# A transformer block with 32 routed experts on one core: first batch loaded ahead, expert pipeline re-ordered, output tiles gathered in four buffers

## The edit

It touches both ends of the kernel and the pipeline of the blocks.

- Front: batch 0 is loaded right after `cT`, batch 1 after all of `wmod`; each has statistics of its own. The modulation of the second layer norm is multiplied and copied after the first keys and values.
- Blocks: on PE the order of a step is turn rows r, turn the product of r-3, up of r-1, down of r-3 (before: rows r, up r-1, product r-2, down r-3). PE and DVE load the numbers of eight experts at the start of a turn instead of one in each step. ACT's order changes likewise, with the copy of the result one step later.
- Output tiles: four buffers instead of two (the new two over the row buffers and `sh`, in one tensor `late`); both loads of a turn are issued at its second block (before: fourth and seventh) and wait for the buffer's sum in the batch before. Four of the last eight tiles are loaded once their rows are scattered, ahead of the last scatter, and summed on DVE; four are left for the end.
- The last batch's routing is chosen before its shared product, and the second table of blocks is turned at block 27 instead of 29.

```diff
             sp.dma_start(cT_s[:], pieces(cT)).then_inc(c_loaded, 16)
+            load_x(0).then_inc(x_loaded[0], 16)
             sp.dma_start(wmod_s[:, :, 0:2 * D], pieces(wmod)[:, :, 0:2 * D]).then_inc(wmod_first, 16)
-            for b in range(2):
-                sp.dma_start(xs[:, NT * b:NT * (b + 1), :], ...).then_inc(x_loaded[b], 16)
             sp.dma_start(wT_s, pieces(wT)).then_inc(w_loaded, 16)
             sp.dma_start(wmod_s[:, :, 2 * D:], pieces(wmod)[:, :, 2 * D:]).then_inc(wmod_rest, 16)
+            load_x(1).then_inc(x_loaded[1], 16)
...
-            statistics(0, [0, 1])
+            dve.wait_ge(x_loaded[0], 16)
+            statistics(0, [0])
             turned_modulation(0)
+            dve.wait_ge(x_loaded[1], 16)
+            sum_ahead(1)
+            statistics(1, [1], at=NT)
...
-        LEFT = NT * SUMMED
+        LEFT = NT * (SUMMED + 1)
-        yt_early = [shared[:], ga_all[:, 2:8, :].rearrange("p b d -> p (b d)")]
+        yt_early = [shared[:], ga_all[:, 2:8, :].rearrange("p b d -> p (b d)"), late[:, 0:ROWS_OF],
+                    late[:, ROWS_OF:2 * ROWS_OF]]
...
             def load_tile(b, half, k):
-                if k not in (3, 6):
+                if k != 1:
                     return
-                j = (3, 6).index(k)
-                if j == 0:
-                    for n in range(XG):
-                        sp.wait_ge(y_scattered[n], 16 * (HALF_TURNS * b + half + FIRST_SUM - 2))
-                        apart(sp)
-                sp.wait_ge(tile_free[j], HALF_TURNS * b + half + 1)
-                apart(sp)
-                sp.dma_start(yt_early[j], outputs_of(NT * b + TILES * half + j)).then_inc(tile_loaded[j], 16)
+                for n in range(XG):
+                    sp.wait_ge(y_scattered[n], 16 * (HALF_TURNS * b + half + FIRST_SUM - 2))
+                    apart(sp)
+                for j in range(TILES * half, TILES * (half + 1)):
+                    sp.wait_ge(tile_summed, NT * b + j + 1)
+                    apart(sp)
+                    sp.dma_start(yt_early[j], outputs_of(NT * b + j)).then_inc(tile_loaded[j], 16)
...
+            for n in range(XG):
+                sp.wait_ge(y_scattered[n], 16 * (done_by(SUMMED) // XG))
+            for j in range(NT):
+                sp.wait_ge(tile_summed, NT * SUMMED + j + 1)
+                sp.dma_start(yt_early[j], outputs_of(NT * SUMMED + j)).then_inc(tile_loaded[j], 16)
...
+            def experts_of_turn(q):
+                if not (isinstance(q, int) and q == 0):
+                    for j in range(DEEP):
+                        pe.reg_mov(turn_ago[j], expert_reg[XG - DEEP + j])
+                if not (isinstance(q, int) and q == BLOCKS // XG):
+                    pe.reg_load(expert_reg, expert_row[0:1, bass.ds(q * XG, XG)])
...
-            run_blocks(pe, [turn_rows, up, load_expert, turn_hidden, down], [0, 1, 0, 2, 3], HEAD,
+            run_blocks(pe, [turn_rows, turn_hidden, up, down], [0, 3, 1, 3], HEAD, experts_of_turn,
                        later=lambda: pe.wait_ge(table_loaded, 2))
...
-            run_blocks(act, [copy_rows, silu, copy_hidden, copy_out], [0, 1, 2, 3], 1, in_turn=store_sums)
+            run_blocks(act, [copy_out, copy_rows, copy_hidden, silu], [4, 0, 3, 1], 1, in_turn=store_sums)
...
-            run_blocks(dve, [load_expert, read_dest, hidden], [1, 1, 1], HEAD, later=second_table_there,
-                       between=last_batch, in_turn=sum_tiles)
+            run_blocks(dve, [read_dest, hidden], [0, 0], HEAD, experts_of_turn, second_table_there, last_batch, sum_tiles)
+
+            for step in (halve, pair_up, finish, gate_tile, add_tile):
+                for j in range(NT):
+                    step(SUMMED, j)
```

More of the change, by code:

```diff
@@ L24 @@
 XG = 8
-YT = 8
 PE_ROWS = 4
@@ L50, in build_adaln_block @@
     HEAD, PAD_TURN, PADS = 4, 2, 4
-    TABLE_AT, TABLE_TURNED = 13, 29
+    TABLE_AT, TABLE_TURNED = 13, 27
     RANKS_AT, PIECES_AT = 1, 5
@@ L123, in build_adaln_block @@
         h = [sb(f"h{p}", [P, NT, D]) for p in (0, 1)]
-        rows = [sb(f"rows{p}", [P, NT, ROW]) for p in (0, 1)]
+        late = sb("late", [P, 2 * NT * ROW + KI * S])
+        rows = [late[:, NT * ROW * p:NT * ROW * (p + 1)].rearrange("p (t r) -> p t r", t=NT) for p in (0, 1)]
+        sh = late[:, 2 * NT * ROW:].rearrange("p (k s) -> p k s", k=KI)
         hT = sb("hT", [P, KD, S])
@@ L132, in build_adaln_block @@
         th = sb("th", [P, S])
-        sh = sb("sh", [P, KI, S])
         esig = sb("esig", [P, NT, E])
@@ L183, in build_adaln_block @@
         piece = h2T[:, 1, S - D:S]
-        row_bufs = [rows[0][:].rearrange("p t r -> p (t r)")[:, D * j:D * (j + 1)] for j in range(TILES)]
-        total = row_bufs
+        total = [routing[:, D * j:D * (j + 1)] for j in range(NT)]
         yb = [h[n // NT][:, n % NT, :] for n in range(XG)]
@@ L291, in build_adaln_block @@
         y_scattered = [sem(f"y_scattered{n}") for n in range(XG)]
-        y_loaded = [sem(f"y_loaded{k}") for k in range(YT)]
-        tile_loaded = [sem(f"tile_loaded{j}") for j in range(TILES)]
-        tile_free = [sem(f"tile_free{j}") for j in range(TILES)]
+        y_loaded = [sem(f"y_loaded{k}") for k in range(NT)]
+        tile_loaded = [sem(f"tile_loaded{j}") for j in range(NT)]
         tile_halved = sem("tile_halved")
@@ L384, in tile_of @@
             return buf[:, bass.ds(NT * b + i, 1), :].rearrange("p a d -> p (a d)")
+        YT = NT
         yt_place = gu_s[:].rearrange("p k e n -> p (k e n)")
@@ L389, in build_adaln_block @@
         y_row = [[t[:, D * j:D * (j + 1)] for j in range(TOP_K)] for t in yt]
-        LEFT = NT * SUMMED
-        assert B * NT - LEFT == YT
+        LEFT = NT * (SUMMED + 1)
+        assert SUMMED == B - 2 and YT == B * NT - LEFT
         def run_tiles(eng, stages):
@@ L399, in run_tiles @@
                         stage(LEFT + k - s, k - s)
-        yt_early = [shared[:], ga_all[:, 2:8, :].rearrange("p b d -> p (b d)")]
-        assert TOP_K * D == KD * 2 * SI + KI * D and B >= 8
+        ROWS_OF = TOP_K * D
+        yt_early = [shared[:], ga_all[:, 2:8, :].rearrange("p b d -> p (b d)"), late[:, 0:ROWS_OF],
+                    late[:, ROWS_OF:2 * ROWS_OF]]
+        assert ROWS_OF == KD * 2 * SI + KI * D and B >= 8 and 2 * ROWS_OF <= 2 * NT * ROW + KI * S
         def outputs_of(n):
@@ L417, in _ @@
             sp.dma_start(cT_s[:], pieces(cT)).then_inc(c_loaded, 16)
+            load_x = lambda b: sp.dma_start(xs[:, NT * b:NT * (b + 1), :], x[b].rearrange("(t p) d -> p t d", p=P))
+            load_x(0).then_inc(x_loaded[0], 16)
             sp.dma_start(wmod_s[:, :, 0:2 * D], pieces(wmod)[:, :, 0:2 * D]).then_inc(wmod_first, 16)
-            for b in range(2):
-                sp.dma_start(xs[:, NT * b:NT * (b + 1), :],
-                             x[b].rearrange("(t p) d -> p t d", p=P)).then_inc(x_loaded[b], 16)
             sp.dma_start(wT_s, pieces(wT)).then_inc(w_loaded, 16)
             sp.dma_start(wmod_s[:, :, 2 * D:], pieces(wmod)[:, :, 2 * D:]).then_inc(wmod_rest, 16)
+            load_x(1).then_inc(x_loaded[1], 16)
             sp.dma_start(gateT_s[:], pieces(gateT)).then_inc(w_loaded, 16)
@@ L437, in _ @@
             sp.dma_start(sdn_s[:], sdnT.rearrange("(k p) n -> p k n", p=P)).then_inc(share_loaded, 16)
+            sp.wait_ge(modT_mm, 2)
             for k in range(KD):
@@ L627, in _ @@
             last.then_inc(gate_mm, 1)
-            turned_modulation(SB)
-            turned_modulation(CB).then_inc(modT_mm, 1)
-            pe.wait_ge(w_loaded, 16 * 3)
+            pe.wait_ge(w_loaded, 16)
             def keys(b):
@@ L654, in front @@
                 values(b)
+                turned_modulation(SB)
+                turned_modulation(CB).then_inc(modT_mm, 1)
+                pe.wait_ge(w_loaded, 16 * 3)
             def back(source, bank_of, tiles):
@@ L819, in _, with expert_of @@
             pe.wait_ge(down_loaded, 16 * 3)
+            DEEP = 3
             expert_reg = [pe.alloc_register(f"expert{n}") for n in range(XG)]
-            def load_expert(i, q, n, at):
-                pe.reg_load(expert_reg[n], expert_row[0:1, bass.ds(i, 1)])
+            turn_ago = [pe.alloc_register(f"expert_ago{n}") for n in range(DEEP)]
+            def experts_of_turn(q):
[4 more added lines that the diff above has]
+                    pe.reg_load(expert_reg, expert_row[0:1, bass.ds(q * XG, XG)])
+            def expert_of(at):
+                reg = expert_reg[at] if at >= 0 else turn_ago[DEEP + at]
+                return pe.snap(reg, min_val=0, max_val=E - 1)
             def turn_rows(i, q, n, at):
@@ L834, in up @@
             def up(i, q, n, at):
-                e = pe.snap(expert_reg[n], min_val=0, max_val=E - 1)
+                e = expert_of(at)
                 pe.wait_ge(xgT_ready, i + 1)
@@ L905, in normal_front @@
                 if not (isinstance(b, int) and b < 2):
-                    act.wait_ge(stats_ready, b)
+                    act.wait_ge(stats_ready, b + 1)
```

(130 more changed lines are left out.)

## The program it belongs to

```python
mod = (silu(c) @ wmod).reshape(8, 6, 1, 256)             # sa, ca, ga, sb, cb, gb
ga, gb = (sign(g) * maximum(abs(g), 0.25) for g in (ga, gb))
h = layernorm(x) * (1 + ca) + sa
kv = h @ W.T;  K, V = kv[..., :256], kv[..., 256:]
x = x + ga * (h + softmax(causal(h @ K.T)) @ V)
h = layernorm(x) * (1 + cb) + sb
scores = sigmoid(h @ gate.T)                             # 32 experts in 8 groups
# the 4 best groups, in them the 6 best experts; weights normalised, times 2.5
routed = sum over a token's 6 experts of w_e * (silu(h @ gu_e[:128].T) * (h @ gu_e[128:].T)) @ dn_e.T
x = x + gb * (routed + shared_expert(h))
```

## Where the time went without the edit

| | before |
|---|---|
| median of 3 runs | 778.59 us (776.38 to 785.39) |
| profiled execution, its own time | 776.7 us |
| profiled execution, span of the trace | 774.9 us |
| PE busy | 699.7 us (90%) |
| DVE busy | 415.1 us (54%) |
| ACT busy | 380.9 us (49%) |
| POOL busy | 415.5 us (54%) |
| L841 PE MATMUL (up), x896 | 231.8 us |
| L874 PE MATMUL (down), x448 | 141.5 us |
| chain that ended last: PE, DVE, DMA | 45%, 20%, 12% of the span |
| of it the wait for the DMA into `ga_all` from `y_dram` | 10% |
| moved by DMA | 146.78 MB, mean 189 GB/s |

### Its profile

One profiled execution on the slowest core, in us unless ns is written; L12 is line 12 of the kernel. 1 busy time (PEld: TensorE's weight loads), 2 busy tenths in 40 slices (PEclk: granted clock), 3 DMA queues, 4 the chain that ended last, 5 costly groups with the idle time before them and its releaser, 6 DMA issues.

```text
span 774.9 us, 19494 instructions
## 1 busy us (share of the span) xinstructions
PE 699.7 (90%) x3422; PEld 520.7 (67%) x3423; DVE 415.1 (54%) x1471; ACT 380.9 (49%) x1179; POOL 415.5 (54%) x437
## 2 busy tenths in 40 slices
PE   2989999999999996899999999999998999898947
PEld 2666766666666654576678878888766666676736
DVE  3257685868586897445433223323455555555525
ACT  2354444343534542245566666666555555555520
POOL 1000757475757575746677776565545454555530
PEclk9999999999999998799999999999999999999989
DMA  5598223232323235746576876565777887777627
GB/s 165 174 361 274 106 90 121 82 121 86 118 85 122 89 121 189 257 129 207 181 257 223 270 235 197 166 182 171 236 240 251 267 270 244 218 249 242 189 107 287
DMA packets 85195, 146.78 MB, mean 189 GB/s; under 512 B 13827, under 2 KB 67485, under 8 KB 84896
## 3 DMA queue, kind: packets, MB, share of 16 engines
q1 hardware_dynamic: 60576, 87.02, 36.0%
q0 software_dynamic: 19968, 55.09, 19.3%
q10 hardware_dynamic: 4608, 4.20, 1.6%
HBM read 81.85 MB, written 68.59 MB: 194 GB/s over the span
## 4 chain that ended last, share of the span: by engine, by line
PE 45%; DVE 20%; DMA 12%; issue 8%; ACT 3%; DVEq 3%; SPq 1%; ACTq 0%; POOL 0%; POOLq 0%
PE bank L841 15%; DMA ga_all<-y_dram 10%; PE bank L874 9%; PE bank L680 4%; PE bank L830 4%; PE bank L647 3%; PE bank L853 2%; PE bank L885 2%; PE bank L804 2%; DVE h2T L1444 2%; DVE dn_s L1347 2%; ACT dn_s L900 1%; DVE dn_s L1350 1%; DMA y_dram<-h,place 1%; DVE th L1221 1%
## 5 line engine op out<-in xcount | busy, mean ns | idle before, releaser
L584 POOL DMA_INDIRECT y_dram<-h,place x224 | 222.6, 994 | 166.5 <-ACT h L1045 60.7
L555 POOL DMA_INDIRECT sorted_dram<-rows,pos x192 | 189.5, 987 | 166.0 <-issue 129.3
L841 PE MATMUL bank<-gu_s,V 128*128 x896 | 231.8, 381 | 6.1 <-ACT V L1025 6.1
L841 PEld LDWEIGHTS bank<-gu_s,V 128*128 128x128 f32 x896 | 152.8, 190 | 20.5 <-issue 8.9
L874 PE MATMUL bank<-dn_s,h2T 128*128 x448 | 141.5, 398 | 0.1
L1045 ACT COPY h<-bank 128x256 f32<-128x256 f32 x224 | 83.7, 374 | 69.0 <-PE bank L874 68.4
L1031 ACT ACTIVATE h2T<-bank 128x128 f32<-128x128 f32 x224 | 62.2, 278 | 69.1 <-PE bank L841 67.8
L1025 ACT COPY V<-bank 128x256 f32<-128x256 f32 x224 | 84.9, 379 | 16.3 <-PE bank L841 10.4
L874 PEld LDWEIGHTS bank<-dn_s,h2T 128*128 128x128 f32 x448 | 67.5, 190 | 24.0 <-issue 5.9
L853 PE MATMUL bank<-ident,h2T 128*128 128x128 f32 x224 | 63.5, 283 | 18.7 <-DVE h2T L1444 18.0
L1037 ACT COPY h2T<-bank 128x128 f32<-128x128 f32 x224 | 58.7, 262 | 19.5 <-PE bank L853 19.2
(11 more groups left out here) (183 smaller groups left out, 982.4 us busy)
## 6 DMA issues: line engine op xcount, KB each, us to landing
hT<-sorted_dram SPq DMA_DIRECT2D x84, 152.0 KB
KT<-sorted_dram SPq DMA_DIRECT2D x84, 152.0 KB
shared<-y_dram SPq DMA_DIRECT2D x12, 768.0 KB
ga_all<-y_dram SPq DMA_DIRECT2D x12, 768.0 KB
gu_s<-guT SPq DMA_DIRECT2D x2, 4096.0 KB, 28.3
gu_s<-y_dram SPq DMA_DIRECT2D x8, 768.0 KB, 9.2
sorted_dram<-pad SPq DMA_DIRECT2D x33, 152.0 KB
V<-sorted_dram SPq DMA_DIRECT2D x28, 152.0 KB
```

What stands on the lines that cost most here:

```text
L555: g.indirect_dma_start(out=sorted_dram[:, :], out_offset=bass.IndirectOffsetOnAxis(ap=pos[p][:, t, j:j + 1].bitcast(U32), axis=0), in_=row ...
L584: g.indirect_dma_start(out=y_dram[:, :], out_offset=bass.IndirectOffsetOnAxis(ap=dest[n][:, 0:1].bitcast(U32), axis=0), in_=yb[n], in_offs ...
L841: last = mm(bank[2 + n % 2][:, 0:2 * I], xgT[n % 2][:, P * k:P * (k + 1)], gu_s[:, k, bass.ds(e, 1), :].rearrange("p a n -> p (a n)"), sta ...
```

## A guess before measuring

PE was taken to bound the blocks, losing time to DVE's waits in turns with tiles. Gains of 33 us (tiles), 8 us (end) and 2 us (start) made 43 us off 778.6: 736 us, range 720 to 754.

## Timing with the edit

Slower: a run takes 0.83% more time than it did.

The changed kernel takes 785.83 us (783.52 to 791.38, 20 runs) against 779.33 us before (776.38 to 785.39, 20 runs): ratio 1.0083, 95% interval 1.0067 to 1.0099. It is slower, by a little under 1%. The profiled execution took 786.3 us, its trace spans 784.4 us.

A forecast was written before the change was run, and what follows sets the result against it.

The forecast's parts named there:

- three gains: Turns with tiles 33 us, the kernel's end about 8 us, its start about 2 us, together 43 us off 778.6.
- The step that failed: Plain turns: PE is full and gains nothing, and fewer register loads are worth little there; no time counted.
- The gain of the tiles: Twelve turns with tiles: earlier loads and the product turned earlier give back 2.8 of 3.1 us a turn, 33 us.
- The two ends: End: four tiles left for PE instead of eight, about 8 us; start: one batch less to wait for, about 2 us.
- The rival named: Turns with tiles: DMA queue already full at share 0.77, turns keep their length, about 780 us; within 1% had chance 0.05.

## Looking back

### Why the prediction was wrong

It forecast 43 us less by three gains and no cost. The gains came, if not in their sizes. The block pipeline, which it took to help DVE in the turns with tiles and to change nothing in the plain ones, cost 40.6 us on balance: with front and tiles changed but the old order of the blocks the kernel took 745.2 us (before: 780.5 on the same chip), with all of the change 785.8.

**The main cause: a ring through ACT.** The change put the copy of a block's result first in ACT's step, and turned the product only one up projection ahead of its down. Down, the copy of its result, the copy of the next rows, the copy of the product and the next down then wait for each other in turn, 1.78 us a step where PE alone needs 1.63. Copying the result behind the product, with nothing else altered ("the ring cut" below), took the kernel from 785.8 to 755.3 us, which is 30.5 of the 40.6 us. The turn with tiles fell too, from 16.1 to 14.7 us: the ring had eaten what the tiles gave.

**The step that failed:** "PE in the plain turns is full and gains nothing; fewer register loads are worth little there." Full was taken to mean that nothing could go wrong there either. The prediction looked at what the new PE order gives DVE, half a step, and not at what it takes from ACT, nor at the diff line in which ACT's copy of the result moves to the front. A row on PE cannot show this: in the changed kernel PE is 47.16 us busy in 50 and runs 231 matmuls, before it was 50.00 and 277, partly since a down that starts late counts as a longer one (424 ns in the mean against 398). The busy share of PE rose from 90% to 91% while that of its weight loads fell from 67% to 65% in a slower kernel. The Trainium skill (Perfetto Trace Analysis, Identifying the Most-Contended Engine) says that matmul busy time is not a good measure of headroom and that the share of weight loads is to be used, beside the share of the peak arithmetic rate; the trace agrees for the weight loads, which fell from 42.04 to 34.13 us in 50 us of plain turns.

**Fewer, larger register loads were a cost.** Eight numbers at a turn's start, with three register moves, leave PE 0.6 to 1.1 us without work ahead of the first rows of a plain turn; one number a step stood behind an up projection of 0.86 us and left no gap. With the ring cut, going back to one a step took the kernel from 755.3 to 745.2 us, the other 10.1 of the 40.6 us, and the plain turn from 14.4 to 13.4 us. Without the ring cut it was worth 9.3 us, in the plain turns alone.

**The new order also gave something.** In the first four turns, while DVE still routes the last batch, the product turned later spares PE waits for DVE, as the prediction argued for the turns with tiles: from 315 to 375 us PE waited 4.9 us for the product with the old block pipeline and 1.5 us with the ring cut and one load a step, and these four turns took 67.5 and 58.8 us. With its two costs taken out, the new order gains there what it still loses later (plain turn 13.4 against 13.1 us, turn with tiles 14.8 against 14.4), and both kernels come to 745.2 us.

**The gain of the tiles was mis-sized:** 2.8 us a turn, 33 us in twelve, were forecast out of a loss of about 3.1. With the old block pipeline and the new loads the turn fell from 16.1 to 14.4 us, 1.6 to 1.7 us a turn or 19 to 20 us in twelve. The loads' lead worked as forecast: DVE's wait for the second tile was gone, and PE's waits for DVE's product in these turns fell from 9.4 us to none. But the prediction put all of the loss on DVE. PE's waits for ACT's copy of rows, 5.5 us in the kernel before, stayed at 4.3 us. Leaving out the stores of the tiles altogether took another 0.74 us a turn: ACT issues two of them at a turn's end and is then late with its next copy of rows, which is in the trace of the kernel before as a wait of 0.49 us on PE behind 1.15 us of stores.

**The two ends** were forecast at 8 us (end) and 2 us (front). With the old block pipeline PE's last sum fell from 15.91 to 8.98 us, 6.9 us, and the first up projection came at 317.25 instead of 324.19 us, 6.9 us, more than three times the forecast. The traces of these two kernels are 31.6 us apart: 6.9 at either end and 17.8 in the turns, about 19 gained with tiles and 1 lost before them. The medians are 35.3 us apart, as the traced execution of the kernel before took 776.7 us.

**The rival named** was a full DMA queue. It is not what happened: the changed kernel's DMA share in a stretch with tiles was 0.74 at 246 GB/s, and with the ring cut the stretch from 600 to 650 us ran at 0.83 and 282 GB/s with more matmuls done. The time it gave, about 780 us, was near the measured one for another reason.

The ring needs engines that work in the order of their instructions. In the kernel before, down's weight load starts 0.11 us ahead of down, under the up projection; in the changed one it starts with down, at the moment ACT's copy is there. The Trainium skill (TensorE: Matmul & The Clock Gate, Architectural detail: the array is 16× 32×32, not 1× 128×128) says that PE may pull weight loads ahead of matmuls in flight, while ACT and DVE keep strict order; both traces agree.

### What to carry to other kernels

When a step's order changes on one engine, follow a block around all engines and add up each closed ring (engine A's work, the copy it waits for, what that copy queues behind); a ring longer than the busiest engine's step sets the pace, and the busy share of that engine will not show it. On an engine that must not stop, spread register loads behind long instructions instead of gathering them. Before a loss per turn is put down to one wait, list every wait of that turn: a second one, here the stores on ACT, keeps what the first gives up.

### What the runs showed of the hardware

Eight register loads on PE at once, with three register moves, cost 1.0 us a turn (plain turn of 14.4 us against 13.4); single ones spread over the steps leave no gap ahead of a turn's first rows. A pair of down matmuls whose weights come late counts as 0.69 us, one whose weights were loaded ahead as 0.60 us. Two DMA issues on ACT keep it from its next copy for 1.3 to 1.5 us; without the stores, their issue and their traffic together, the kernel was 0.74 us a turn shorter.
